# Mixing the first batch's channels ahead of its nodes, by way of a DRAM buffer

### What is the reference?

```python
# x: B=8, C=128, N=512, T=64 float32
xw = einsum('bcnt,dc->bdnt', x, W_w) + W_b
x_in = transpose(xw, (0, 3, 2, 1))
h = x_in.sum(axis=1)                                   # sum over time
e = h @ a_vec[:c] + transpose(h @ a_vec[c:])
adj1 = softmax(relu(einsum('btnc,mc->bnm', x_in, memory) / sqrt(c)))
adj2 = softmax(relu(einsum('bnc,bmc->bnm', h, h) / sqrt(c)))
adj_w = softmax(e * cw + (stack([adj1, adj2], -1) @ fc_w[0] + fc_b[0]) * cwa)
adj = adj_w * mask_of_top_k(adj_w, k=int(0.8 * n))     # per row
xh = einsum('bcnt,bnm->bcmt', xw, adj)                 # over the nodes
xh = einsum('bcnt,cd->bdnt', xh, theta)
out = einsum('bcnt,dc->bdnt', xh, conv_w) + conv_b
return out * emb + x
```

### Which lines change?

For batch 0 alone the channels are mixed first. Each time-sum chunk stays where it landed (`homes`, buffers that are free in the beginning), PE multiplies it with P in eight groups of columns (`mix_first`), ACT copies the product over the chunk (`take_first`), and SP stores it to a DRAM buffer, from which batch 0's transposed x is then loaded. Eleven chunks are mixed before the first projection, the other 21 beside the making and searching of batch 0's adjacency. `node` then gives the mixed result directly: it adds a bias matmul from the adjacency's column sums (`sum_first`, `take_sums`, `low_sums`), and `scale_first` takes the place of `split_y`, `channel_mix` and `scale_out`. The x of batch 0 comes by plain transfers from SP. Of batch 1's chunks, 22 are added up by GpSimd in the beginning and ten are folded by PE. The first searches of batch 1 stand in other units.

```diff
-MAKE_1 = [5, 8, 22, 26]
-SEARCH_1 = [20, 20, 38, 38]
-SPREAD_1 = [18, 18, 20, 20]
-MASK_1 = [38, 39, 59, 60]
+MAKE_1 = [2, 5, 18, 24]
+SEARCH_1 = [16, 16, 39, 39]
+SPREAD_1 = [23, 23, 22, 22]
+MASK_1 = [39, 40, 61, 61]
+MIXED_EARLY = 11
+ADDED = 22
+GROUPS = CN * T // P
...
+def mixing_at(b, u):
+    if b == -2:
+        return [MIXED_EARLY + k for k in range(2) if u == 53 + k]
+    return [j for j in range(MIXED_EARLY + 2, CHUNKS) if b == -1 and u == 2 * (j - MIXED_EARLY - 2)]
+def taking_at(b, u):
+    if b == -2:
+        return [MIXED_EARLY - 1] if u == 47 else []
+    return [j for j in range(MIXED_EARLY, CHUNKS) if b == -1 and u == 2 * (j - MIXED_EARLY)]
...
+            mixed_xt = mixed.rearrange("(i p) (q k) c -> q p i (k c)", p=P, k=2)
+            mixed_chunks = mixed.rearrange("(j n) (u g) c -> j (n u) (g c)", n=CN, g=GROUPS)
+            def store_first(j):
+                sp.wait_ge(first_taken, j + 1)
+                landed = first_out_a if j < HOMES_A else first_out_b if j < HOMES_A + HOMES_B else first_out_c
+                sp.dma_start(mixed_chunks[j], home(j)).then_inc(landed, 16)
...
+                    if g < FIRST:
+                        sp.dma_start(xt_in[:, g % XT, :, :, :].rearrange("p i k c -> p i (k c)"), mixed_xt[g]).then_inc(xt_landed[g % XT], 16)
+            def load_x(g):
+                if g < FIRST:
+                    if g >= XN:
+                        sp.wait_ge(row_done, 2 * (g - XN + 1))
+                    sp.dma_start(x_nat[:, g % XN, :, :], x_flat[g]).then_inc(x_landed[g % XN], 16)
...
+            for j in range(CHUNKS):
+                store_first(j)
+                if j >= MIXED_EARLY:
+                    load_chunk(CHUNKS + STAGE + j - MIXED_EARLY)
+            for k in range(CHUNKS - MIXED_EARLY, CHUNKS - STAGE):
+                load_chunk(CHUNKS + STAGE + k)
+            sp.wait_ge(first_out_a, 16 * HOMES_A)
+            sp.wait_ge(first_out_b, 16 * HOMES_B)
+            sp.wait_ge(first_out_c, 16 * (CHUNKS - HOMES_A - HOMES_B))
+            for g in range(XT):
+                load_xt(g)
+            for g in range(XN):
+                load_x(g)
...
+            def mix_first(j):
+                pe.wait_ge(first_in[j], 16)
+                if j >= 2:
+                    pe.wait_ge(first_taken, j - 1)
+                columns = home(j).rearrange("p (n g) -> p g n", g=GROUPS)
+                for k in range(GROUPS):
+                    last = nc.tensor.matmul(mix_banks(j)[:, k // 4, (k % 4) * P:(k % 4 + 1) * P], columns[:, k, :], pT[:, :], start=True, stop=True)
+                last.then_inc(first_mixed, 1)
...
+                if g < FIRST:
+                    if g == 0 and s == 0:
+                        pe.wait_ge(bias_ready, 1)
+                    last = nc.tensor.matmul(o, pb_rows[0:96, :], column_sums[0:96, :], start=False, stop=True)
...
+            def sum_first():
+                pe.wait_ge(relu_done, NT)
+                pe.wait_ge(erow_ready, 2)
+                for i in range(NT):
+                    pe.wait_ge(alo_ready, i + 1)
+                    nc.tensor.matmul(ps_adj[:, 1, :], parts[:, :], adj_hi[:, 0, i, :], start=i == 0, stop=False)
+                    last = nc.tensor.matmul(ps_adj[:, 1, :], parts[:, :], adj_lo[:, 0, i, :], start=False, stop=i == NT - 1)
+                last.then_inc(bias_done, 1)
...
+            for j in range(MIXED_EARLY):
+                mix_first(j)
...
+                if g == 0:
+                    sum_first()
...
-                if g >= 2:
+                if g - 2 >= FIRST:
                     channel_mix(g - 2)
...
+            def take_first(j):
+                act.wait_ge(first_mixed, j + 1)
+                act.wait_ge(summed, j + 1)
+                nc.scalar.copy(home(j), mix_banks(j)[:, :, :].rearrange("p s n -> p (s n)")).then_inc(first_taken, 1)
...
+            def take_sums():
+                act.wait_ge(bias_done, 1)
+                nc.scalar.copy(column_sums[:, :], ps_adj[:, 1, :]).then_inc(sums_high, 1)
...
-                if g >= 1:
+                if g - 1 >= FIRST:
                     split_y(g - 1)
                     set_bias(g - 1)
...
+            def add_slots(j):
...
+                nc.gpsimd.tensor_tensor(added[:, 0, :], slots[:, 0, :], (ones if j == 1 else added)[:, 0, :], ALU.add).then_inc(added_0, 1)
...
+            def low_sums():
+                dve.wait_ge(sums_high, 1)
+                V.tensor_tensor(column_sums[32:64, :], ps_adj[32:64, 1, :], column_sums[32:64, :], ALU.subtract).then_inc(bias_ready, 1)
+            def scale_first(g):
+                dve.wait_ge(node_done, g + 1)
+                if g >= OB:
+                    dve.wait_ge(stored[g % OB], 16 * (g // OB))
+                V.scalar_tensor_tensor(o_sb[:, g % OB, :, :], first_banks(g)[:, :, :], cb_sb[:, 0:1], emb_sb[:, None, :].to_broadcast([P, 2, N]), ALU.add, ALU.mult).then_inc(scaled_ready, 1)
...
             for g in range(STEPS + 3):
                 b, u = g // PAIRS, 2 * (g % PAIRS)
-                if g >= 3:
+                if 0 <= g - 1 < FIRST:
+                    scale_first(g - 1)
+                if g - 3 >= FIRST:
                     scale_out(g - 3)
-                if 1 <= g <= STEPS:
+                if FIRST <= g - 1 < STEPS:
                     split_y(g - 1)
```

More of the change, by code:

```diff
@@ L70, in masking, with project_h_at, adding_at, folding_at @@
     return [(b + 1, i) for i in range(NT) if 0 <= b + 1 < B and start[i] + offset == u]
+def project_h_at(r):
+    return PROJECT_H_1 if r == 1 else PROJECT_H
 def project_wh_at(r):
-    return PROJECT_WH_0 if r == 0 else PROJECT_WH
+    return PROJECT_WH_0 if r in (0, 1) else PROJECT_WH
+def mixing_at(b, u):
[6 more added lines that the diff above has]
+    return [j for j in range(MIXED_EARLY, CHUNKS) if b == -1 and u == 2 * (j - MIXED_EARLY)]
+def adding_at(b, u):
+    if b == -2:
+        return {45: [0, 1], 50: [2], 53: [3], 57: [4]}.get(u, [])
+    return [k for k in range(5, ADDED) if b == -1 and u == 2 * (k - 5)]
+def folding_at(b, u):
+    return [k for k in range(ADDED, CHUNKS) if b == -1 and u == 38 + k - ADDED]
 def chunks_at(u):
@@ L121, in build @@
         pb_split = sb("pb_split", [P, 2, P], F32R)
+        column_sums = sb("column_sums", [P, N], F32R)
+        pb_rows = sb("pb_rows", [P, P], F32R)
+        parts = sb("parts", [P, P], F32R)
         bias_e = sb("bias_e", [P, 2, N])
@@ L137, in build @@
         rec = sb("rec", [P, NT])
+        EARLY = 2 * 4 + 4 * XS
+        with nc.sbuf_tensor("early", [P, EARLY, 2, N], F32) as early:
+            pass
+        adj_hi = sb("adj_hi", [P, 2, NT, N], F32R)
+        adj_lo = sb("adj_lo", [P, 2, NT, N], F32R)
+        xt_hi = sb("xt_hi", [P, XS, NT, 2, P], F32R)
+        xt_lo = sb("xt_lo", [P, XS, NT, 2, P], F32R)
+        y_hi = sb("y_hi", [P, YB, 2, N], F32R)
+        y_lo = sb("y_lo", [P, YB, 2, N], F32R)
         ps_y = [ps(f"ps_y{i}", [P, 2, N]) for i in range(YP)]
@@ L141, in build @@
         ps_adj = ps("ps_adj", [P, 2, N])
+        first_in = [sem(f"first_in{j}") for j in range(CHUNKS)]
+        first_mixed = sem("first_mixed")
+        sums_high = sem("sums_high")
+        first_taken = sem("first_taken")
+        first_out_a = sem("first_out_a")
+        first_out_b = sem("first_out_b")
+        first_out_c = sem("first_out_c")
+        added_0 = sem("added_0")
+        added_1 = sem("added_1")
         weights_in = sem("weights_in")
@@ L145, in build @@
         xt_landed = [sem(f"xt_landed{i}") for i in range(XT)]
+        x_landed = [sem(f"x_landed{i}") for i in range(XN)]
         xb_set = sem("xb_set")
@@ L186, in build, with home, mix_banks, first_banks @@
         N_WEIGHTS, N_TABLES = 16 * 9, 16 * 3
+        homes = [rest[:, 0:2, :], prob[:, 2:4, :], rest[:, 2:4, :]]
+        homes += [early[:, k, :, :] for k in (0, 1, 4, 5, 2, 3, 6, 7)]
+        homes += [early[:, k, :, :] for k in range(8, EARLY)]
+        homes += [o_sb[:, k, :, :] for k in range(OB)]
+        homes += [x_nat[:, k, :, :] for k in range(XN)]
+        homes += [xt_in[:, k, :, :, :].rearrange("p i s c -> p (i s c)").rearrange("p (s n) -> p s n", s=2) for k in range(XT)]
+        HOMES_A, HOMES_B = 3, 4
+        assert len(homes) == CHUNKS
+        def home(j):
+            return homes[j].rearrange("p s n -> p (s n)")
+        def mix_banks(j):
+            return ps_y[0] if j % 2 == 0 else ps_out
+        def first_banks(g):
+            return (ps_y[0], ps_y[1], ps_out)[g % 3]
+        added = bias_e
+        def stage_slot(c):
+            return (c - CHUNKS) % STAGE
+        def stage_count(c):
+            return 16 * ((c - CHUNKS) // STAGE + 1)
         def stage_slots(c):
-            return stage[:, c % STAGE, :, :].rearrange("p n t -> p (n t)").rearrange("p (k n) -> p k n", n=N)
+            return stage[:, stage_slot(c), :, :].rearrange("p n t -> p (n t)").rearrange("p (k n) -> p k n", n=N)
         def wh_banks(r):
@@ L208, in load_chunk @@
```

(95 more changed lines are left out.)

116 lines of the change are left out of this document (64 added, 52 removed).

### What does the profiler show before the change?

The page is one execution under the profiler, slowest core; times in us unless marked ns, Lnnn a source line. Parts: engine busy times, 40 slices in busy tenths (PEclk is TensorE's granted clock), DMA queues, the critical chain, the costliest instruction groups (busy, mean ns, idle before and its releaser), DMA issues.

```text
span 2050.5 us, 23800 instructions
## 1 busy us (share of the span) xinstructions
PE 1922.5 (94%) x8132; PEld 1530.5 (75%) x8132; DVE 1680.9 (82%) x2418; ACT 929.9 (45%) x1111; POOL 1566.8 (76%) x1316
## 2 busy tenths in 40 slices
PE   0949989999999999999999999999999999999997
PEld 0427767787877877877777877777778788888886
DVE  7796999999979998899979999799988787643333
ACT  0315444545454444544445544544445454444432
POOL 0106877878888788887888888887888888888886
PEclk9969999999999999999999999999999999999999
DMA  9848989799998999899998999899997889989997
GB/s 361 313 139 236 308 266 266 195 313 292 330 256 238 322 301 312 213 283 299 322 285 205 320 295 317 238 247 319 306 274 192 222 212 241 235 217 233 233 231 175
DMA packets 150071, 541.33 MB, mean 264 GB/s; under 512 B 17088, under 2 KB 17600, under 8 KB 149952
## 3 DMA queue, kind: packets, MB, share of 16 engines
q1 hardware_dynamic: 113088, 405.59, 56.7%
q0 software_dynamic: 36864, 134.23, 34.5%
HBM read 405.54 MB, written 134.22 MB: 263 GB/s over the span
## 4 chain that ended last, share of the span: by engine, by line
PE 58%; DVE 36%; issue 3%; DMA 2%; ACT 0%; POOL 0%; POOLq 0%; SPq 0%; DVEq 0%; ACTq 0%
PE ps_y L326 14%; PE ps_y L327 14%; PE ps_y L328 14%; DVE low L600 5%; DVE o_sb L660 5%; DVE xs L551 5%; DVE rest L609 5%; DVE y_lo L654 4%; PE ps_out L351 4%; PE ps_out L353 4%; PE ps_out L352 4%; DVE work L579 3%; DVE adj_lo L617 2%; DMA stage<-x_time_dram 2%; DVE prob L613 2%
## 5 line engine op out<-in xcount | busy, mean ns | idle before, releaser
L513 POOL TENSOR_TENSOR o_sb<-o_sb,x_nat 128x512 f32<-128x512 f32 x512 | 666.0, 1335 | 311.7 <-DVE o_sb L660 236.7
L326 PE MATMUL ps_y<-adj_hi,xt_hi 128*128 128x512 f32 x2048 | 816.5, 399 | 34.2 <-DVE adj_lo L617 34.2
L327 PE MATMUL ps_y<-adj_lo,xt_hi 128*128 128x512 f32 x2048 | 800.9, 391 | 0.0
L328 PE MATMUL ps_y<-adj_hi,xt_lo 128*128 128x512 f32 x2048 | 800.2, 391 | 0.0
L503 POOL TENSOR_TENSOR xt_lo<-xt_in,xt_hi 128x512 fp32r<-128x512 f32 x512 | 677.9, 1359 | 68.3 <-ACT xt_hi L457 68.3
L660 DVE TENSOR_TENSOR o_sb<-ps_out,emb_sb 128x1024 f32<-128x1024 f32 x256 | 311.9, 1218 | 319.9 <-PE ps_out L353 319.9
L469 ACT CAST y_hi<-ps_y 128x1024 fp32r<-128x1024 f32 x256 | 259.4, 1013 | 535.9 <-PE ps_y L328 535.8
L326 PEld LDWEIGHTS ps_y<-adj_hi,xt_hi 128*128 128x128 f32 x2048 | 386.9, 189 | 125.2 <-DVE adj_lo L617 37.5
L327 PEld LDWEIGHTS ps_y<-adj_lo,xt_hi 128*128 128x128 f32 x2048 | 386.9, 189 | 87.7 <-issue 8.1
L328 PEld LDWEIGHTS ps_y<-adj_hi,xt_lo 128*128 128x128 f32 x2048 | 386.7, 189 | 81.8
L463 ACT COPY x_nat<-bias_e 128x1024 f32<-128x1024 f32 x256 | 269.4, 1052 | 115.9 <-POOL o_sb L513 70.4
(11 more groups left out here) (77 smaller groups left out, 1075.8 us busy)
## 6 DMA issues: line engine op xcount, KB each, us to landing
xt_in<-xt_dram SPq DMA_DIRECT2D x256, 512.0 KB, 4.6
x_nat<-x_dram POOLq DMA_DIRECT2D x256, 512.0 KB, 8.0
out_dram<-o_sb SPq DMA_DIRECT2D x256, 512.0 KB, 4.9
stage<-x_time_dram SPq DMA_DIRECT2D x224, 512.0 KB, 8.4
stage<-x_dram SPq DMA_DIRECT2D x32, 512.0 KB, 4.5
cw_sb<-cw_dram SPq DMA_DIRECT2D x1, 1024.0 KB, 7.7
cwa_sb<-cwa_dram SPq DMA_DIRECT2D x1, 1024.0 KB, 9.9
memT_sb<-mem_t_dram SPq DMA_DIRECT2D x1, 256.0 KB, 5.6
```

What stands on the lines that cost most here:

```text
L326: nc.tensor.matmul(o, xt_hi[:, g % XS, s, i, :], hi, start=i == 0, stop=False)
L327: nc.tensor.matmul(o, xt_hi[:, g % XS, s, i, :], lo, start=False, stop=False)
L328: last = nc.tensor.matmul(o, xt_lo[:, g % XS, s, i, :], hi, start=False, stop=i == NT - 1)
L513: nc.gpsimd.tensor_tensor(o_sb[:, g % OB, s, :], o_sb[:, g % OB, s, :], x_nat[:, g % XN, s, :], ALU.add).then_inc(row_done, 1)
```

### What were the times without the change?

| what | value |
|---|---|
| time, median of 3 runs | 2063.03 us (2055.47 to 2064.38) |
| profiled execution, its own time | 2052.33 us |
| its span | 2050.5 us |
| PE, DVE, POOL, ACT busy | 94%, 82%, 76%, 45% |
| granted TensorE clock, mean | 0.985 |
| HBM over the span | 263 GB/s |

### What was expected?

PE, DVE and DMA were all taken as close to their limits in the first batch. A 38 us gain there less 10 us lost in the beginning gave 28 us faster: 2035 us, range 2010 to 2066 us.

### Did it help?

Run time went up by 0.58%.

The changed kernel takes 2072.49 us (median, 2067.36 to 2076.48), the kernel before 2061.24 us beside it: ratio 1.0058, 95% interval 1.0043 to 1.0073. It is slower by 0.6%, where 1.4% faster was forecast. The profiled execution after took 2072.49 us (span 2070.4 us), close to its median; the one of before, 2052.33 us, is shorter than 25 others of its kernel (2053.06 to 2066.47 us). So the two profiles stand 20 us apart and the medians 11 us: the traces show where time goes, the medians how much.

What follows compares the result with a forecast made beforehand.

Steps and rivals of the forecast that it cites:

- The first batch's gain: Batch 0's 32 pairs: PE, DVE and DMA work fall together, 6.8 us a pair, 218 us against 256, a gain of 38 us.
- The eleven early chunks: Before the first projection: 88 small fp32 products at 0.50 us take 44 us, so projection and search come 10 us later.
- The rest of the beginning: Between first projection and first pair: no loss counted beyond the projection's 10 us; the 21 later chunks add nothing.
- the prediction's other case: Beginning: 0.80 us products delay projection about 36 us, later chunks or last stores 15 us more; 2076 us; slower 0.13.
- The stores: Beginning: 32 stores need 48 us of DMA, counted as nothing since DMA is nearly idle, 0.10, from 130 to 160 us.

### Why was the prediction wrong?

The forecast was 2035 us, 28 us faster: 38 us gained in the first batch, 10 us lost in the beginning, nothing else. The measured kernel takes 2072.5 us, 11 us more than before. Two things made that. The beginning lost 49.3 us and not 10, and so took back the 41.5 us that the first batch gained. And the changed list of buffers made the matmuls of every batch slower, which cost about 11.6 us: with 480 unused bytes in the changed kernel these matmuls are as fast as before and the kernel takes as long as the one before, at a ratio of 1.0005. So the loss comes from the place of the buffers, and the missing gain from the beginning.

- **The slower kernel: where the buffers lie.** This step was missing from the prediction. The change allocates adjacency, x halves and y behind a row of small buffers, 32 bytes off where they were against the folded matrices, and mixing and bias matmuls stand 0.233 us apart, not 0.227. With 480 unused bytes ahead of them, and nothing else changed, the steps are back at 0.226 to 0.227 us and the kernel takes 2060.9 us, a ratio of 1.0005 (0.9988 to 1.0022) to the kernel before. So about 11.6 us (5 more or less by the two intervals), as much as the whole measured loss, hang on it; what the beginning, the first batch and the end leave over in the two traces (49.3 - 41.5 + 4.4 = 12 us) is not seen in the padded kernel's median, and as the trace of before is of an execution 9 us below its kernel's median, two traces can't settle a rest of that size. The reverse was run as well: two pads in the kernel before, which shift its adjacency by 32 bytes, slow its node matmuls from 0.227 to 0.233 us and the kernel by 1.0% (0.7% to 1.3%).
- **The first batch's gain: right in kind and size.** 38 us were forecast from PE, DVE and DMA all falling together. From its first matmul after the last adjacency part to batch 1's first, the batch took 248.7 us before (152.28 to 400.95 us) and 207.2 us after (201.58 to 408.80 us): 41.5 us less, at 6.5 us a pair where 6.8 were forecast. That the difference came so near owes something to luck: both lengths had been put too high, at 256 and 218 us.
- **The eleven early chunks: right.** 0.50 us a product and 10 us of delay were forecast; 0.48 us and 8.8 us were measured (the projection at 59.64 and not 50.80 us), and only 6.2 us of it reached the search, as the projection's first two instructions took 1.02 us and not 2.07.
- **The rest of the beginning: the step that failed.** The sum had 10 us for the beginning in all; it became 49.3 us. The 21 later chunks were put at nothing in it, without a reason, and stood only in the prediction's other case. That one put the beginning at 51 us, near the measured 49.3, but by chance: 36 of its 51 us came from products of 0.80 us, and they took 0.48. The later chunks are 21 x 3.82 = 80 us of PE work. PE works through its queue in order, so the scores of two tiles, batch 1's folds and its projection stood behind chunks; GpSimd's new additions of chunks stood ahead of its part of the scores. The search on DVE, on which the first pair waits, had four waits of 34.5 us together, and the kernel before has none longer than 1.12 us there.
- **Why no single limit explains the 49 us.** With seven eighths of the later mixing left out the first pair came 13.0 us earlier (188.60 us), with the same work in a better order 2.3 us (199.26 us), with both 19.4 us (182.19 us). With both, the transfers were full (DMA share 1.03 from 130 to 160 us), x landed at 171.40 us and PE's folds of batch 1 (the matmuls that add up its chunks), which had waited 6.90 us for a chunk, ended at 172.32 us. PE's work, the order in the queues, and the transfers with what waits for them are three limits close behind each other, at about 199, 189 and 182 us. Some 30 us of delay remain with both edits; 6 to 9 of them are the early chunks, and the rest was not taken apart further.
- **The stores: nearly right for this kernel.** Nothing was counted for 48 us of stores as DMA had stood idle. With the stores cut to one row each and x taken from another array, the start came 4 us earlier and the kernel took 2069.6 us, 3 us less than the change, which lies within the intervals of the two ratios. Whether they hold up the start once PE and the queues are out of the way was not separated from the loads.
- **The end.** From the last DVE operation to the end it is 9.8 us before and 14.3 us after, 4.4 us more. The kernels built from the change all have 13.7 to 14.3 us there, the padded kernel before 9.7 us. What causes it was not tried.

Of TensorE's order the Trainium skill says, on the page TensorE: Matmul & The Clock Gate, section Step-by-step: what each phase is for, that matmuls stay in program order and only weight loads are pulled ahead. The trace agrees: the scores at 104.46 us follow six chunks without a gap, though DVE was idle for them for 12.45 us.

The same section of the Trainium skill says that PE has two SBUF read ports and that loading the next weights takes no read bandwidth from the running matmul. Here a matmul's step depends on where its weights lie against its streamed operand: 0.226 us with both at the same place within 512 bytes, 0.233 us at 128 bytes apart. If the two reads were wholly independent the distance should not matter, so the measurement does not bear that out; what in the chip ties the step to the distance is not shown by these runs.

### What carries over to other kernels?

When work is moved into a stage that looks idle, price all of it on the in-order queue where it is put, and look at who waits behind it; a busy share of some tenths says nothing about a search that needs one result from the middle of that queue. When a change touches the list of buffers, compare the start-to-start step of matmuls that the change doesn't touch: if it moved, pad the buffers so that weights and streamed operands keep their distance, before judging the change itself. And where a stage has several limits within 20 us of each other, as this beginning at about 199, 189 and 182 us, taking one away shows only the distance to the next.

### What did the runs show of the hardware that was not expected?

- Back-to-back matmuls of 512 columns with fp32r operands step at 0.226 to 0.228 us with weights and streamed operand at the same place within 512 bytes (node matmuls at 0.228 us where both lay 32 bytes past a multiple of 128), and at 0.231 to 0.234 us at 32, 96 or 128 bytes apart. Legality isn't in question: the Trainium skill, on the page SBUF — State Buffer, section Operand start alignment, has a multiple of four bytes for fp32, and 32 bytes off is one; what it costs is shown by these runs.
- A multiplication of 128x512 elements on DVE, 0.69 us in the kernel before (at 68.09 us), took 1.63 us in the changed one at 74.72 us, while GpSimd added up a chunk (72.86 to 75.80 us). Whether the one caused the other was not tried.
